# A graph network's last neighbour sum: one-hot blocks made by ScalarE and VectorE instead of by VectorE alone

**Profiler page.** The page is one execution under the profiler, slowest core; times in us unless marked ns, Lnnn a source line. Parts: engine busy times, 40 slices in busy tenths (PEclk is TensorE's granted clock), DMA queues, the critical chain, the costliest instruction groups (busy, mean ns, idle before and its releaser), DMA issues. The chain is left out here.

```text
span 5690.5 us, 73733 instructions
## 1 busy us (share of the span) xinstructions
PE 3832.3 (67%) x20008; PEld 3228.1 (57%) x20008; DVE 2880.2 (51%) x9298; ACT 1485.1 (26%) x3554; POOL 3922.0 (69%) x4031
## 2 busy tenths in 40 slices
PE   3777777764533333777777776767666668888885
PEld 3677677743433333577777774666656664555554
DVE  4666656563222222443333355777777766555552
ACT  2222222220000000233333334565666520000002
POOL 6777777707777777477777745777777716777774
PEclk6555555576665656877777778999999978999997
DMA  4433333323222112422222215555666602222221
GB/s 123 112 103 109 105 106 107 98 98 98 53 54 53 52 52 52 140 60 60 60 60 60 60 50 169 159 159 158 160 158 160 158 15 77 57 57 58 57 56 41
DMA packets 393959, 515.66 MB, mean 91 GB/s; under 512 B 103178, under 2 KB 279137, under 8 KB 393177
## 3 DMA queue, kind: packets, MB, share of 16 engines
q0 software_dynamic: 128128, 265.50, 18.7%
q1 hardware_dynamic: 262745, 245.10, 14.3%
q10 hardware_dynamic: 2689, 0.36, 0.0%
HBM read 466.63 MB, written 43.94 MB: 90 GB/s over the span
## 5 line engine op out<-in xcount | busy, mean ns | idle before, releaser
L1650 POOL DMA_INDIRECT arena<-tab_x,idx_a x880 | 831.6, 945 | 314.3 <-issue 266.7
L996 POOL DMA_INDIRECT arena<-tab_rel,idx_b x782 | 761.7, 974 | 392.3 <-issue 238.1
L691 POOL DMA_INDIRECT arena<-tab,idx_a x832 | 823.0, 989 | 259.4 <-issue 252.4
L503 POOL DMA_INDIRECT arena<-tab_rel,idx_b x782 | 742.1, 949 | 267.7 <-issue 238.1
L1091 POOL DMA_INDIRECT arena<-tab_h,idx_a x686 | 695.6, 1014 | 268.4 <-issue 208.7
L1037 PE MATMUL PS<-arena,att 128*128 x1664 | 359.5, 405 | 594.5 <-DMA arena<-tab_rel,idx_b 574.4
L1037 PEld LDWEIGHTS PS<-arena,att 128*128 128x128 f32 x1664 | 335.6, 309 | 619.4 <-issue 619.4
L1014 DVE TENSOR_SCALAR att<-iota_row,drel,wgt 128x128 f32<-128x128 f32 x832 | 222.5, 365 | 694.4 <-PE PS L1037 694.3
L595 DVE TENSOR_TENSOR arena<-arena,PS 128x128 f32 x832 | 240.7, 289 | 597.5 <-PE PS L559 521.0
L1147 PE MATMUL PS<-arena,H 128*128 128x512 f32 x1200 | 534.6, 599 | 0.8 <-ACT arena L1105 0.8
L555 PE MATMUL PS<-arena,att 128*128 x1664 | 372.6, 365 | 221.3 <-DMA arena<-tab_rel,idx_b 204.8
(11 more groups left out here) (386 smaller groups left out, 6651.7 us busy)
## 6 DMA issues: line engine op xcount, KB each, us to landing
arena<-pair_d SPq DMA_DIRECT2D x220, 256.0 KB
arena<-tab_u SPq DMA_DIRECT2D x880, 64.0 KB
arena<-drel_rows SPq DMA_DIRECT2D x104, 512.0 KB
tab_rel<-arena SPq DMA_DIRECT2D x50, 512.0 KB
arena<-tab_rel,idx_b POOLq DMA_INDIRECT x1564, 2.5
arena<-tab_x,idx_a POOLq DMA_INDIRECT x880
arena<-tab,idx_a POOLq DMA_INDIRECT x832
arena<-tab_h,idx_a POOLq DMA_INDIRECT x686
```

What stands on the lines that cost most here:

```text
L503: pool.indirect_dma_start(out=G[:, o:o + D], out_offset=None, in_=table, in_offset=bass.IndirectOffsetOnAxis(ap=idx_row[:, c:c + 1], axis= ...
L691: pool.indirect_dma_start(out=G[:, o:o + 136], out_offset=None, in_=tab0, in_offset=bass.IndirectOffsetOnAxis(ap=idx_src[:, 8 * s + k:8 * ...
L996: pool.indirect_dma_start(out=G[:, o:o + D], out_offset=None, in_=table, in_offset=bass.IndirectOffsetOnAxis(ap=idx_row[:, c:c + 1], axis= ...
L1650: pool.indirect_dma_start(out=G[:, o:o + D], out_offset=None, in_=tab_x, in_offset=bass.IndirectOffsetOnAxis(ap=idx_pair[:, 4 * g + u:4 * ...
```

**Starting point.**

- time, median of 3 runs: 5684.31 us (5679.63 to 5695.45)
- profiled execution, its own time: 5692.24 us
- its span in the trace: 5690.5 us
- mean granted TensorE clock: 0.743
- busy: PE, DVE, ACT, POOL: 3832.3, 2880.2, 1485.1, 3922.0 us
- the stage of the change, first to last gather's issue: 4719.8 to 5623.2 us

**Computes.**

```python
src, dst = (edge_index[0], edge_index[1])
...
h = h + agg_edge
neigh = jax.ops.segment_sum(h[src], dst, num_segments=N)
z = h + neigh
z = jax.nn.relu(_bn(z @ mlp_w1 + mlp_b1, mlp_g1, mlp_bb1))
z = jax.nn.relu(_bn(z @ mlp_w2 + mlp_b2, mlp_g2, mlp_bb2))
```

**Change tried.** For each quad's 25 `SEL` blocks, the tiles with c % 3 of 0 or 1 (17 of them, `ACT_TILES`) are made on ScalarE in two steps: `DIST = |SRC - node|` with activation Abs (the bias is `away`, the negated node number), then `SEL = relu(1 - DIST)` with activation Relu. `DIST` has two buffers. The other eight (`DVE_TILES`) and all `M` blocks stay on VectorE as they were. ScalarE's list issues `distance(j+1)` ahead of `select(j)`; the copy out of `BANK` stands behind the second select of the next quad, and the copy into `G` behind the fifth. `sel_done` becomes two semaphores, `sel_act` and `sel_dve`; a pick waits for that of its maker, SyncE for both. VectorE makes `away` once. GpSimd's list does not change.

```diff
+            DIST = [A[:, o + 512 * i:o + 512 * (i + 1)] for i in range(2)]
...
+            ACT_TILES = [c for c in range(NT) if c % 3 < 2]
+            DVE_TILES = [c for c in range(NT) if c % 3 == 2]
...
                         if q >= 2:
-                            sp.wait_ge(sel_done, NT * (q - 1))
+                            sp.wait_ge(sel_act, NA * (q - 1))
+                            sp.wait_ge(sel_dve, ND * (q - 1))
...
                 @block.scalar
                 def _(act):
-                    for q in range(QUADS):
+                    def distance(j):
+
+                        q, c = j // NA, ACT_TILES[j % NA]
+                        if j % NA == 0:
+                            act.wait_ge(s_src[q % 2], 16 * (q // 2 + 1))
+                        if j >= 2:
+                            act.wait_ge(sel_act, j - 1)
+                        nc.scalar.activation(DIST[j % 2], SRC[q % 2], ACT.Abs, bias=away[:, c:c + 1]
+                                             ).then_inc(dist_done, 1)
+
+                    def select(j):
+
+                        i = NT * (j // NA) + ACT_TILES[j % NA]
+                        act.wait_ge(dist_done, j + 1)
+                        if i >= NS:
+                            act.wait_ge(pick_done, i - NS + 1)
+                        nc.scalar.activation(SEL[i % NS], DIST[j % 2], ACT.Relu, bias=ones[:, 0:1], scale=-1.0
+                                             ).then_inc(sel_act, 1)
...
+                    for j in range(NA * QUADS + 5):
+                        if j + 1 < NA * QUADS:
+                            distance(j + 1)
+                        if j < NA * QUADS:
+                            select(j)
+                        if j >= NA + 1 and (j - 1) % NA == 0:
+                            rows_out((j - 1) // NA - 1)
+                        if j >= NA + 4 and (j - 4) % NA == 0:
+                            rows_in((j - 4) // NA - 1)
...
-                    for c in range(NT):
+                    for c in DVE_TILES:
                         select(0, c)
                     for s in range(SETS):
                         for q, c in chunks(s):
-                            select(q, c)
+                            if c in DVE_TILES:
+                                select(q, c)
```

More of the change, by code:

```diff
@@ L1050, in stage_last_sum @@
             o += 1024
-            ROWS_T, node = A[:, o:o + 512], A[:, o + 512:o + 512 + NT]
+            DIST = [A[:, o + 512 * i:o + 512 * (i + 1)] for i in range(2)]
+            o += 1024
+            ROWS_T, node, away = A[:, o:o + 512], A[:, o + 512:o + 512 + NT], A[:, o + 544:o + 544 + NT]
             zeros = A[:, 30208:30720]
-            assert o + 512 + NT <= 30208
+            assert o + 544 + NT <= 30208
             BANK = PS[:, 3584:4096]
@@ L1061, in stage_last_sum @@
             m_done, sum_done, s_zero = sem(name + "_m"), sem(name + "_s"), sem(name + "_z")
-            sel_done, pick_done, rows_done, turn_done, made = (
-                sem(name + x) for x in ("_sel", "_pick", "_rows", "_turn", "_made"))
+            sel_act, sel_dve, pick_done, rows_done, turn_done, made, dist_done = (
+                sem(name + x) for x in ("_sela", "_seld", "_pick", "_rows", "_turn", "_made", "_dist"))
+            ACT_TILES = [c for c in range(NT) if c % 3 < 2]
+            DVE_TILES = [c for c in range(NT) if c % 3 == 2]
+            NA, ND = len(ACT_TILES), len(DVE_TILES)
             def gathers(g):
@@ L1097, in _, with rows_out, rows_in @@
                 def _(act):
-                    for q in range(QUADS):
+                    def distance(j):
[13 more added lines that the diff above has]
+                                             ).then_inc(sel_act, 1)
+                    def rows_out(q):
                         act.wait_ge(pick_done, NT * (q + 1))
                         nc.scalar.copy(ROWS_T, BANK).then_inc(rows_done, 1)
+                    def rows_in(q):
                         act.wait_ge(turn_done, q + 1)
@@ L1106, in _ @@
                                        ).then_inc(made, 1)
+                    act.wait_ge(s_node, 2)
+                    distance(0)
+                    for j in range(NA * QUADS + 5):
[7 more added lines that the diff above has]
+                            rows_in((j - 4) // NA - 1)
                 @block.vector
@@ L1111, in _ @@
                                       ).then_inc(s_node, 1)
+                    dve.wait_ge(s_node, 1)
+                    dve.tensor_scalar(away, node, -1.0, None, ALU.mult).then_inc(s_node, 1)
                     dve.memset(zeros, 0.0).then_inc(s_zero, 1)
                     dve.tensor_scalar(pos, estep[:], 4 * RG - 1, None, ALU.bitwise_and).then_inc(s_pos, 1)
-                    dve.wait_ge(s_node, 1)
                     def select(q, c):
                         i = NT * q + c
-                        if c == 0:
+                        if c == DVE_TILES[0]:
                             dve.wait_ge(s_src[q % 2], 16 * (q // 2 + 1))
@@ L1123, in select @@
                         dve.tensor_scalar(SEL[i % NS], SRC[q % 2], node[:, c:c + 1], None, ALU.is_equal
-                                          ).then_inc(sel_done, 1)
-                    for c in range(NT):
+                                          ).then_inc(sel_dve, 1)
+                    for c in DVE_TILES:
                         select(0, c)
@@ L1143, in pick @@
                         i = NT * q + c
-                        pe.wait_ge(sel_done, i + 1)
+                        if c in DVE_TILES:
+                            pe.wait_ge(sel_dve, ND * q + DVE_TILES.index(c) + 1)
+                        else:
+                            pe.wait_ge(sel_act, NA * q + ACT_TILES.index(c) + 1)
                         if c == 0 and q:
```

**Predicted.** GpSimd issuing gathers bounds the stage; of their 47.3 us excess 11 stay, so 36 us off 5692.2 gives 5656, and 7.9 lower for the runs' median 5648 us; range 5633 to 5668.

**After the run.** Run time went down by 0.58%.

The changed kernel takes 5650.51 us (median of 4 runs, 5646.54 to 5653.79), the kernel before 5684.69 us beside it. The ratio is 0.9942, with a 95% interval of 0.9929 to 0.9955: 33 us faster, between 26 and 40. The prediction was 5648 us.

The account below looks back on a forecast made before the run.

Parts of the forecast that it names:

- The runs' 31 us: Gathers beside VectorE's 23 runs of seven or eight unpaused selects: 31.1 us of excess, forecast to become nothing.
- The worse end, 7 us: At worst, the first select behind the M blocks joins them, holding a gather 0.3 us in each of 24 quads.
- Single selects: 6.3 us: The 192 selects left on VectorE cost gathers 0.033 us each, 6.3 us; at worst 13.6.
- M blocks: 5 us: Gathers meeting VectorE's 832 remaining M blocks alone: 5 us of excess, between 3 and 6.
- ScalarE's pair: 1.37 us: Abs and Relu for one block on ScalarE take 0.75 + 0.62 us; a quad's 17 pairs 23.3 us, hidden.
- The copies' cover: Copy into G ends at 5055.2, was 5052.7; TensorE's gather waits cover it, `made` some 6 us early.
- No pick waits: TensorE's picks at 0.86 us never wait for ScalarE's blocks, made at 0.93 us a tile.
- The lead of eight blocks: The ring is eight tiles ahead of the picks, loses 0.07 a tile and regains it in the sets' products.
- The rivals: Three alternatives: VectorE's time counts (5664 us, chance 0.11), any writer delays (5675, 0.08), ScalarE bound (5739, 0.06).
- VectorE's busy time: Every select and M block holds GpSimd alike: 20.6 us off, 5664 us; chance 0.11.
- any writer: Any engine's writes into SBUF delay gathers, ScalarE's too: gain only 9 us, 5675 us; chance 0.08.
- ScalarE as the bound: ScalarE decides from 2.0 us a pair; at 2.23, 39.1 us a quad, +55 us, 5739 us; chance 0.06.

Follow-up runs that it names:

- e1_interleave: Kernel before, all 25 blocks on VectorE, with the eight selects behind the sixteen M blocks alternating with the last eight of these: 5667.5 us, ratio 0.9965.
- e6_half: Changed kernel with 13 of 25 blocks on ScalarE, 12 on VectorE, and the copy into G one pair earlier: ratio 0.9936 to the kernel before.
- e3_act_beside: Kernel before, VectorE making all 25 blocks, plus ScalarE's 408 pairs of Abs and Relu into spare blocks nobody reads: ratio 1.0005.
- e10_two_abs: Changed kernel with one more Abs for each ScalarE block, into a spare block: ratio 0.9933 to the kernel before.
- e2_ring4: Kernel before with four blocks in the ring SEL instead of eight: ratio 1.0001.
- e11_three_abs: Changed kernel with two more Abs for each ScalarE block, into spare blocks: 5873.9 us, ratio 1.0327 to the kernel before.

**Why the prediction was right.**

- **What bounds.** GpSimd's gathers set the end before and after: 0.3 us of waits for TensorE in 686 gathers, and the stage's end moved by 37.1 us (its last gather ends at 5587.1 instead of 5624.2).
- **The runs' 31 us.** They went to nothing, as taken, and with e1_interleave they go too while VectorE keeps all its work. The worse end, 7 us for a select that joins the M blocks, didn't come: the longest gather is 1437 ns. The prediction's reading of the runs was too even: 13 of the 23 held a gather until 0.3 to 0.4 us before their end, and beside the other ten no gather took more than 1.31 us.
- **Single selects: 6.3 us.** 6.1 measured (213 gathers, 192 selects). **M blocks: 5 us.** 5.6 measured (149 gathers). Together 11 forecast, 12.3 measured.
- **ScalarE's pair: 1.37 us.** 0.63 + 0.74 = 1.37 measured. The int32 source costs nothing that matters: 722 ns for Abs, 710 for Relu on float.
- **The copies' cover.** `made` came later and nobody waited in the even part, from 4965 us on. By the prediction's own rows it is 5052.09 + 5.2 + 3.2 - 5055.2 = 5.3 us early, not 6. In the first quads TensorE lost 1.5 us a quad instead of the 1 forecast (30.5 against 29.0), and caught up.
- **"No pick waits"** was wrong in the small. TensorE's weight loads waited 119 times for ScalarE's blocks, 35.5 us together, where before they waited 41 times and 10.0 us for VectorE's (so TensorE's waits were not "always for a gather" then either). Nearly all of the 119 stand at the picks of tiles 4, 7, 13, 19 and 22, some 0.24 us each in nearly every quad: each is the second of two neighbouring tiles of ScalarE's. The lead of eight blocks that the argument counted on was used up there. Its 0.86 us for a pick should have been 7.89 / 9 = 0.88, which changes nothing. The waits cost nothing because TensorE had spare time: its wait for gathers fell from 5.2 us on the mean to 98.6 / 24 = 4.1.
- **The rivals.** VectorE's busy time (5664 us) is refuted by the excess in e1_interleave and e6_half, any writer by e3_act_beside, and ScalarE as the bound at the price of 1.37 by the change itself and by e10_two_abs. Rows 10 had spoken against the first rival already: VectorE is busy there for 775.57 of 1100 us, if with other instructions, and the gathers take 945 ns. The first rival had a sentence of the Trainium skill on its side (SBUF — State Buffer, Who interferes with whom), that of a VectorE instruction in a two-port mode and GpSimd the one that issues first has the shared ports for the whole instruction, and the other is wholly blocked. The page speaks of a single instruction. Here a single select cost 0.03 us, a gather that met M blocks lost 0.04 (5.6 / 149), and it was beside selects back to back that gathers took 1.5 to 3.1 us.

Left open: why M blocks let a gather through and selects in a row often don't, and what sets the ten runs that let gathers through apart from the thirteen that didn't. Both are `tensor_scalar` on VectorE; selects read int32 and are four times as wide. No run here varied type and width by themselves, or moved the gathers' start against the selects'.

**What to carry to other kernels.**

Where GpSimd issues gathers without a pause and sets the end, look at its longest gathers and at what VectorE does beside them: a run of instructions like these selects, without a pause, can hold one until about its end, though each of them alone costs next to nothing. Such a run arises where VectorE catches up behind other work; break it by mixing in other instructions, or give part of it to an engine that has time, and check that engine's time per period against the bound's. Here ScalarE's price could be read to the hundredth of a microsecond from earlier stages of the same trace.

**What the runs showed of the hardware.**

- **What can hold a gather is selects in a row, not a busy VectorE; and not every row of them does.** In e1_interleave VectorE is busy for nine microseconds almost without a break, with selects and M blocks alternating, and gathers take 0.95 us; with four selects in a row (e2_ring4) one took 2.35. In the kernel before, ten of the 23 runs let their gathers through. One of them, first VectorE, then GpSimd:

```profile
5011.98 2.99 DVE L1123 TENSOR_SCALAR arena<-arena 128x512 f32<-128x512 int32 x7
```

```profile
5011.41 0.95 POOL L1091 DMA_INDIRECT arena<-tab_h,idx_a  x1 [0.30 <-issue]
5012.66 1.25 POOL L1091 DMA_INDIRECT arena<-tab_h,idx_a  x1 [0.30 <-issue]
5014.22 1.18 POOL L1091 DMA_INDIRECT arena<-tab_h,idx_a  x1 [0.30 <-issue]
```

  The second of these gathers starts and ends within the run, so a gather doesn't need a gap between selects.
- **TensorE's granted clock was highest where none of its waits was long.** With all blocks on ScalarE (e5_all_act) a window from 4866.9 to 5520 us has a granted clock of 1.00, the level of 2.4 GHz throughout, where the changed kernel has 0.94 and the kernel before 0.92; e5_all_act first, then the changed kernel:

```profile
4866.90:5520.00 653.10, 593.04 (x2217) 309.46 (x2216) 129.10 (x608) 638.06 (x974) 494.85 (x520) 1.00 0.23 61
4866.90:5520.00 653.10, 586.49 (x2224) 347.76 (x2223) 197.03 (x744) 453.40 (x681) 496.14 (x516) 0.94 0.23 60
```

The columns are the window and its length, the busy time of PE, PEld, DVE, ACT and POOL, the clock, the DMA share and GB/s. Before, TensorE stood still once a quad for some 5 us; behind one such wait it ran its next products in 3.17 us instead of 1.95. In e5_all_act it waits for ScalarE over and over, but its weight loads never longer than 1.6 us for a block (the whole stage's line):

```profile
PEld PS L1192 <- ACT arena L1119: 237.4, 317, 1.6
```

In that window its waits for the copy into `G` are at most 1.5 us long. In e10_two_abs, with waits of up to 3.5 us for a block and 3.3 for the copy, the same window has 0.94; in e11_three_abs, with up to 5.3 us for a block, 0.89. In the changed kernel the longest wait in it is 4.8 us, for a gather, in the kernel before 6.6. Of these five windows, then, only the one without a long wait has 1.00; no run changed TensorE's waits alone, so that the waits are the cause is not shown. The higher clock of e5_all_act didn't move the end, which its gathers set.
